# FP4 weight staging of a fused attention and FFN block: out of the first batch's stages into one pipelined stage of 68 items, with weights stored already transposed

## The edit

The pump and its calls inside the first batch element go. Ahead of the first batch element stands a loop of its own over the same 68 items, with three staging buffers, loads issued three items ahead on SyncE's and ScalarE's queues in turn, rounding instructions as wide as the item (1024 or 768 columns), and the last multiply of an item placed after the next item's rounding has been issued. TensorE then transposes the item block by block, ScalarE copies it out of PSUM, and it is stored in the layout in which the FFN reads it, in runs of 256 bytes. In every batch element, one plain DMA for each of the three weights takes the place of the 38 DMA transposes.

```diff
-    wg_d = nc.dram_tensor("wg_d", [I, D], BF16, kind="Internal").ap()
+    wg_d = nc.dram_tensor("wg_d", [128, NCD, I], BF16, kind="Internal").ap()
...
-        def pump_wq():
...
-            P.emit("sync", lambda e, win=win, r0=r0, p0=p0, plen=plen, stg=stg: e.dma_start(
-                out=stg, in_=win[r0:r0 + 128, p0:p0 + plen]),
-                waits=[(s_wq, s_wq.n), (s_ve, s_ve.n)], inc=(s_wq, 16))
-            P.wait("vector", [(s_wq, s_wq.n), (s_wq, wq_state["bfrd"][wp])])
-            for hh in range(0, plen, 512):
-                hl = min(512, plen - hh)
-                tok = quant_pre(stg[:, hh:hh + hl], WQ_U, WQ_M, WQ_QS, hl)
-                quant_deq(tok, stgb[:, hh:hh + hl], hl)
...
+        def wq_load(j):
+            win, wout, kind, c, p0, plen = wq_items[j]
+            sl = j % 3
+            sem = s_wl[sl]
+            stg = vf(W_STG[sl], plen)
+            P.emit("sync" if j % 2 == 0 else "scalar",
+                   lambda e, win=win, c=c, p0=p0, plen=plen, stg=stg: e.dma_start(
+                       out=stg, in_=win[c * 128:(c + 1) * 128, p0:p0 + plen]),
+                   waits=[(sem, sem.n), (s_ve, stg_free[sl])], inc=(sem, 16))
+            load_tok[j] = sem.n
+
+        def wq_flush(k):
+            win, wout, kind, c, p0, plen, tok = deq_pend[k]
+            wp = k % 2
+            g = plen // 128
+            stgb = vb(W_QBF[wp], plen)
+            ve_q = quant_deq(tok, stgb, plen, extra_pe_wait=stgb_rd[wp])
+            for t in range(g):
+                P.emit("tensor", lambda e, stgb=stgb, t=t: e.transpose(
+                    ps_t[:, t * 128:(t + 1) * 128], stgb[:, t * 128:(t + 1) * 128], idn[:]),
+                    waits=([(s_ve, ve_q), (s_ac, s_ac.n), (s_po, po_const)] if t == 0 else []),
+                    inc=((s_pe, 1) if t == g - 1 else None))
...
+            P.emit("scalar", lambda e, stg2=stg2, g=g: e.copy(stg2, ps_t[:, 0:g * 128]),
+                   waits=[(s_pe, s_pe.n)] + ([(ssem, store_tok[k - 2])] if k >= 2 else []),
+                   inc=(s_ac, 1))
...
+                P.emit("sync" if k % 2 == 0 else "scalar",
+                       lambda e, wout=wout, c=c, stg2=stg2: e.dma_start(
+                           out=wout[:, :, c * 128:(c + 1) * 128],
+                           in_=stg2.rearrange("p (c i) -> p c i", i=128)),
+                       waits=[(s_ac, ac_e), (ssem, ssem.n)], inc=(ssem, 16))
...
+        for k in range(NWQ):
+            win, wout, kind, c, p0, plen = wq_items[k]
+            sl = k % 3
+            P.wait("vector", [(s_wl[sl], load_tok[k])])
+            ve0 = s_ve.n
+            tok = quant_pre(vf(W_STG[sl], plen), W_U[k % 2], W_M[k % 2], W_QS[k % 2], plen)
+            stg_free[sl] = ve0 + 4
+            deq_pend[k] = (win, wout, kind, c, p0, plen, tok)
+            if k + 3 < NWQ:
+                wq_load(k + 3)
+            if k >= 1:
+                wq_flush(k - 1)
+        wq_flush(NWQ - 1)
...
         for b in range(NB):
             barrier()
...
-                if b == 0:
-                    pump_wq()
-                    pump_wq()
...
-            for c in range(NCD):
-                P.emit("sync", lambda e, c=c, wgq=wgq: e.dma_start_transpose(
-                    wgq[:, c, :], wg_d[:, c * 128:(c + 1) * 128]),
-                    waits=([(s_wq, ws_w), (s_w, s_w.n)] if c == 0 else []), inc=(s_w, 16))
...
+            P.emit("sync", lambda e, wgq=wgq: e.dma_start(out=wgq, in_=wg_d[:]),
+                   waits=[(s_ws2[0], ws_stageW2[0]), (s_ws2[1], ws_stageW2[1]),
+                          (s_w, s_w.n)], inc=(s_w, 16))
...
-            for it in range(NI):
-                P.emit("sync", lambda e, it=it, wdq=wdq: e.dma_start_transpose(
-                    wdq[:, it, :], wd_d[:, it * 128:(it + 1) * 128]),
...
+            P.emit("sync", lambda e, wdq=wdq: e.dma_start(out=wdq, in_=wd_d[:]),
```

More of the change, by code:

```diff
@@ L84, in build_core_program @@
     wo_d = nc.dram_tensor("wo_d", [128, NCD, D], BF16, kind="Internal").ap()
-    wg_d = nc.dram_tensor("wg_d", [I, D], BF16, kind="Internal").ap()
-    wu_d = nc.dram_tensor("wu_d", [I, D], BF16, kind="Internal").ap()
-    wd_d = nc.dram_tensor("wd_d", [D, I], BF16, kind="Internal").ap()
+    wg_d = nc.dram_tensor("wg_d", [128, NCD, I], BF16, kind="Internal").ap()
+    wu_d = nc.dram_tensor("wu_d", [128, NCD, I], BF16, kind="Internal").ap()
+    wd_d = nc.dram_tensor("wd_d", [128, NI, D], BF16, kind="Internal").ap()
     es = ExitStack()
@@ L170, in build_core_program @@
         STATS = [ln_base + 31488, ln_base + 31616]
[L172 to L181, removed]
+        wbase = F_WG
+        W_STG = [wbase, wbase + 4096, wbase + 8192]
+        W_QBF = [wbase + 12288, wbase + 14336]
+        W_U = [wbase + 16384, wbase + 20480]
+        W_M = [wbase + 24576, wbase + 28672]
+        W_ST2 = [wbase + 32768, wbase + 34816]
+        W_QS = [wbase + 36864, wbase + 37632]
+        assert W_QS[1] + 768 <= HEAP_BYTES, (wbase,)
         ps_a = es.enter_context(nc.psum_tensor("ps_a", [128, 1024], F32))
@@ L194, in build_core_program @@
         s_zg = [Sem(es, nc, "s_zg0"), Sem(es, nc, "s_zg1")]
-        s_wq = Sem(es, nc, "s_wq")
         s_st = Sem(es, nc, "s_st")
@@ L201, in build_core_program @@
         s_po = Sem(es, nc, "s_po")
-        ALL = (s_x, s_w, s_sc, s_sc2, s_zg[0], s_zg[1], s_wq, s_st, s_ws, s_pe,
-               s_ve, s_ac, s_po)
+        s_wl = [Sem(es, nc, "s_wl0"), Sem(es, nc, "s_wl1"), Sem(es, nc, "s_wl2")]
+        s_ws2 = [Sem(es, nc, "s_ws2a"), Sem(es, nc, "s_ws2b")]
+        ALL = (s_x, s_w, s_sc, s_sc2, s_zg[0], s_zg[1], s_st, s_ws, s_pe, s_ve, s_ac, s_po,
+               s_wl[0], s_wl[1], s_wl[2], s_ws2[0], s_ws2[1])
         P = Prog()
@@ L300, in build_core_program @@
         P.wait("vector", [(s_ws, ws_attnW)])
-        wq_chunks = []
+        wq_items = []
         for win, wout in ((wg_in, wg_d), (wu_in, wu_d)):
             for ic in range(NI):
-                wq_chunks.append((win, wout, ic * 128, 0, D))
+                wq_items.append((win, wout, "gu", ic, 0, D))
         for c in range(NCD):
-            for p0, plen in ((0, 1024), (1024, 1024), (2048, 768)):
-                wq_chunks.append((wd_in, wd_d, c * 128, p0, plen))
-        wq_state = {"i": 0, "bfrd": [0, 0]}
@@ L311, in pump_wq @@
-        def pump_wq():
[L312 to L316, removed]
-            wp = k % 2
-            stg = vf(WQ_STG, plen)
-            stgb = vb(WQ_BF[wp], plen)
-            P.emit("sync", lambda e, win=win, r0=r0, p0=p0, plen=plen, stg=stg: e.dma_start(
-                out=stg, in_=win[r0:r0 + 128, p0:p0 + plen]),
-                waits=[(s_wq, s_wq.n), (s_ve, s_ve.n)], inc=(s_wq, 16))
-            P.wait("vector", [(s_wq, s_wq.n), (s_wq, wq_state["bfrd"][wp])])
-            for hh in range(0, plen, 512):
-                hl = min(512, plen - hh)
-                tok = quant_pre(stg[:, hh:hh + hl], WQ_U, WQ_M, WQ_QS, hl)
-                quant_deq(tok, stgb[:, hh:hh + hl], hl)
[L328 to L332, removed]
@@ L334, in build_core_program @@
-        ws_stageW_v = [None]
-        def ws_stageW_final():
-            while wq_state["i"] < len(wq_chunks):
-                pump_wq()
-            if ws_stageW_v[0] is None:
-                ws_stageW_v[0] = s_wq.n
-            return ws_stageW_v[0]
+            for p0 in range(0, I, 1024):
+                wq_items.append((wd_in, wd_d, "wd", c, p0, min(1024, I - p0)))
+        NWQ = len(wq_items)
+        stg_free = [stg_rd[0], stg_rd[1], 0]
+        load_tok = [0] * NWQ
+        store_tok = [0] * NWQ
@@ new lines, in build_core_program @@
+        deq_pend = [None] * NWQ
+        def wq_load(j):
[8 more added lines that the diff above has]
+            load_tok[j] = sem.n
@@ new lines, in wq_flush @@
+        def wq_flush(k):
+            win, wout, kind, c, p0, plen, tok = deq_pend[k]
+            wp = k % 2
+            g = plen // 128
[6 more added lines that the diff above has]
+                    inc=((s_pe, 1) if t == g - 1 else None))
+            stgb_rd[wp] = s_pe.n
+            stg2 = vb(W_ST2[wp], plen)
+            ssem = s_ws2[wp]
+            P.emit("scalar", lambda e, stg2=stg2, g=g: e.copy(stg2, ps_t[:, 0:g * 128]),
+                   waits=[(s_pe, s_pe.n)] + ([(ssem, store_tok[k - 2])] if k >= 2 else []),
+                   inc=(s_ac, 1))
+            ac_e = s_ac.n
+            if kind == "gu":
+                P.emit("sync" if k % 2 == 0 else "scalar",
[3 more added lines that the diff above has]
+                       waits=[(s_ac, ac_e), (ssem, ssem.n)], inc=(ssem, 16))
+            else:
+                t0 = p0 // 128
+                P.emit("sync" if k % 2 == 0 else "scalar",
+                       lambda e, t0=t0, c=c, g=g, stg2=stg2: e.dma_start(
+                           out=wd_d[:, t0:t0 + g, c * 128:(c + 1) * 128],
+                           in_=stg2.rearrange("p (t i) -> p t i", i=128)),
+                       waits=[(s_ac, ac_e), (ssem, ssem.n)], inc=(ssem, 16))
```

(26 more changed lines are left out.)

## The program it belongs to

```python
xn = _layernorm(x, axis=-1)
x = x + attn(xn, WQ, WK, WV, WO) + ffn(xn, w_gate, w_up, w_down)

# attn: 16 heads of 64, causal softmax over 2048 tokens
# ffn, I = 2816:
def fp4_quant_dequant(x):                     # blocks of 16 along the last dim
    xb = x.reshape(shape[:-1] + (shape[-1] // 16, 16))
    scale = jnp.maximum(jnp.max(jnp.abs(xb), axis=-1, keepdims=True) / 6.0, 1e-12)
    xn = xb / scale
    idx = jnp.searchsorted(_MID, jnp.abs(xn))
    return (_GRID[idx] * jnp.sign(xn) * scale).reshape(shape)
def fp4_linear(x, w):
    return einsum('bsk,nk->bsn', fp4_quant_dequant(x), fp4_quant_dequant(w))
h = _silu(fp4_linear(x, w_gate)) * fp4_linear(x, w_up)
return fp4_linear(h, w_down)
```

## Where the time went without the edit

| | |
|---|---|
| median time (2 runs) | 9187.08 us (9152.26 to 9221.9) |
| the profiled execution: its time, and its span on the slowest core | 9166.66 us, 9165.1 us |
| spans of the 8 cores | 9110.9 to 9165.1 us |
| busy: PE, DVE, ACT, POOL | 5206.4, 3264.7, 2326.4, 2248.8 us |
| mean granted TensorE clock | 0.719 of full speed |
| stretch 168 to 2391 us, first batch element up to its output projection: PE, DVE busy | 625.1, 686.7 us of 2223 |
| stretch 3322 to 4346 us, the same stages of the second: PE, DVE busy | 625.6, 225.2 us of 1024 |
| stretch 2391 to 3322 us, projection and FFN of the first: PE, DVE busy | 675.4, 469.3 us of 931 |

### Its profile

One profiled execution on the slowest core, in us unless ns is written; L12 is line 12 of the kernel. 1 busy time (PEld: TensorE's weight loads), 2 busy tenths in 40 slices (PEclk: granted clock), 3 DMA queues, 4 the chain that ended last, 5 costly groups with the idle time before them and its releaser, 6 DMA issues.

```text
span 9165.1 us, 82072 instructions; the slowest of 8 cores (9110.9 to 9165.1 us)
## 1 busy us (share of the span) xinstructions
PE 5206.4 (57%) x20864; PEld 2106.5 (23%) x20864; DVE 3264.7 (36%) x5856; ACT 2326.4 (25%) x4044; POOL 2248.8 (25%) x2405
## 2 busy tenths in 40 slices
PE   0111302256677754766677737666777557666777
PEld 0000101011133322211233313111333222112333
DVE  1444433210146655000266552001466550002665
ACT  0111100145211123455011133552111234550111
POOL 0222222221024422111033321110244221110333
PEclk9555656566588876766788868666888767667888
DMA  4111111000320010000500010003200100005000
GB/s 137 36 36 37 36 41 44 29 8 1 66 78 35 35 55 21 10 1 10 121 35 35 35 49 16 1 1 66 78 35 35 55 21 10 1 10 121 35 35 35
DMA packets 354234, 355.00 MB, mean 39 GB/s; under 512 B 284032, under 2 KB 286080, under 8 KB 351616
## 3 DMA queue, kind: packets, MB, share of 16 engines
q1 hardware_dynamic: 352384, 347.66, 12.9%
q10 hardware_dynamic: 1408, 2.10, 0.1%
HBM read 186.65 MB, written 93.85 MB: 31 GB/s over the span
## 4 chain that ended last, share of the span: by engine, by line
PE 34%; DVE 27%; issue 10%; POOL 10%; ACT 9%; DMA 8%; DVEq 1%; POOLq 0%; ACTq 0%; SPq 0%
PE ps_c L584 10%; DVE heap L239 5%; ACT heap L571 4%; DVE heap L230 4%; DVE heap L261 4%; DVE heap L233 3%; PE ps_a L777 3%; POOL heap L578 3%; POOL heap L249 3%; PE ps_a L556 3%; POOL heap L251 3%; PE ps_c L680 3%; DVE heap L242 3%; PE ps_a L715 2%; DVE heap L797 2%
## 5 line engine op out<-in xcount | busy, mean ns | idle before, releaser
L249 POOL TENSOR_TENSOR heap<-heap 128x512 f32<-128x512 f32 (+1 forms) x648 | 877.7, 1355 | 4343.5 <-DVE heap L245 3517.4
L584 PE MATMUL ps_c<-heap 128*65 128x512 bf16 (+3 forms) x2560 | 1092.9, 464 | 1102.3 <-POOL heap L578 684.9
L597 DVE CAST heap<-ps_c 64x512 bf16<-64x512 f32 x256 | 174.9, 683 | 2540.4 <-PE ps_c L584 2519.2
L578 POOL TENSOR_TENSOR heap<-heap,tri 128x128 bf16<-128x128 bf16 x1024 | 437.0, 427 | 2270.4 <-ACT heap L571 2159.9
L571 ACT ACTIVATE heap<-ps_a 128x512 bf16<-128x512 f32 (+1 forms) x1280 | 640.4, 551 | 1064.4 <-PE ps_a L556 1024.4
L251 POOL TENSOR_TENSOR heap<-heap 128x512 f32<-128x512 f32 (+1 forms) x648 | 780.1, 1204 | 95.3 <-POOL heap L249 3.5
L584 PEld LDWEIGHTS ps_c<-heap 128*65 128x65 bf16 x2560 | 313.6, 122 | 1990.4 <-issue 1977.7
L827 PE MATMUL ps_c<-heap 128*128 128x512 bf16 x2816 | 717.4, 421 | 5.0 <-ACT heap L861 5.0
L261 DVE TENSOR_TENSOR heap<-heap 128x512 bf16<-128x512 f32 (+1 forms) x648 | 428.0, 661 | 670.5 <-POOL heap L251 669.2
L446 PE MATMUL ps_t<-idn,heap 128*128 128x128 bf16 x480 | 60.6, 306 | 1058.0 <-ACT heap L406 996.7
L571 ACT ACTIVATE heap<-ps_b 128x512 bf16<-128x512 f32 (+2 forms) x1280 | 590.5, 524 | 0.0
(11 more groups left out here) (72 smaller groups left out, 6021.6 us busy)
## 6 DMA issues: line engine op xcount, KB each, us to landing
heap<-x SPq DMA_DIRECT2D x128, 512.0 KB, 3.5
attn_scr<-heap SPq DMA_DIRECT2D x64, 512.0 KB, 2.6
heap<-attn_scr SPq DMA_DIRECT2D x64, 512.0 KB
out<-heap SPq DMA_DIRECT2D x64, 512.0 KB, 2.6
heap<-w_gate SPq DMA_DIRECT2D x22, 512.0 KB, 3.4
heap<-w_up SPq DMA_DIRECT2D x22, 512.0 KB, 3.5
heap<-wv_d SPq DMA_DIRECT2D x4, 2048.0 KB, 7.9
heap<-wq_d SPq DMA_DIRECT2D x4, 2048.0 KB, 12.5
```

The lines of the kernel that those rows point to most:

```text
L249: P.emit("gpsimd", lambda e: e.tensor_tensor(u, u, M, op=ALU.add), waits=[(s_ve, ve_m), (s_po, s_po.n)], inc=(s_po, 1))
L578: P.emit("gpsimd", lambda e, eb=eb: e.tensor_tensor(eb[:, 0:128], eb[:, 0:128], tri[:], op=ALU.mult), waits=[(s_ac, ac_exp), (s_po, s_po.n ...
L584: pr=pr, s_=s_, vst=vst, jm=jmax: e.matmul(pv[:, off:off + n], vst[:, j, pr * 2 + s_, 0:65], eb[:, 0:n], start=(j == 0), stop=(j == jm - 1)),
```

## Expected

Weight rounding in VectorE's and SyncE's queues was taken to bound the first batch element. 9187 - 1211 + 572 = 8548 us, or by pieces 168 + 572 + 4 x 1946 = 8524 us; taken as 8535 us, range 8440 to 8640.

## Measured

Faster: a run takes 6.1% less time than it did.

The changed kernel takes 8627.09 us (median of 11 runs, 8619.08 to 8690.94); beside it the kernel before took 9214.97 us (median of 10 runs, 9152.26 to 9261.25). The ratio is 0.9388, 95% interval 0.9356 to 0.942: 6.1% faster. The profiled execution took 8647.72 us, its cores 8582.6 to 8646.1 us.

What follows compares the result with a forecast made beforehand.

Steps and rivals of the forecast that it cites:

- main cause: First batch element: weight rounding in VectorE's and SyncE's queues bounds it, each item holding VectorE about 20 us.
- The cost taken off the first batch element: First batch element: it takes 3156.7 us, the next 1945.7 us; the pumped items' 1211 us on the path are removed.
- The new stage: Ahead of the first batch element: 68 unoverlapped items, 8.5 us per wide, 6.5 us per 768-column item, 562 us plus about 10.
- The rival: New stage: load, rounding, transpose, copy and store do not overlap, items stay at 20 us, total 9312 us; no separate chance.
- the DMA transposes that become plain loads: Every batch element, beside normalisation, output projection and first FFN tile: replacing the transposes was counted as nothing.

## Review

### Why the prediction was right in its main cause and 92 us short in its sum

The forecast was 8535 us, 8440 to 8640; the kernel took 8627 us.

**The main cause was named rightly: the weight rounding stopped being a serial chain.** Before, each of 68 weight items held VectorE for about 20 us; where the old chain runs alone, 6.0 us of them are waits for GpSimd and 5.9 us for the previous item's store and its own load. With three load buffers and the closing multiply (which ends an item's rounding) put behind the next item's preparation an item takes 8.50 us. That it is the chain and not the place is shown by the run that only moved the old chain ahead of the first batch element: 9319 us, 1.3% slower than before. The pipelined stage with the old layout and the old transposing reloads took 8544 us, so the staging alone carries all of the gain. Of the 19.9 - 8.5 = 11.4 us saved per item, the deferred multiply is 3.1 us (without it the kernel took 8832 us); the other 8.3 us are the early loads, the stores off the chain and the wider instructions, which no run separated.

**The cost taken off the first batch element, 1211 us, was right.** That element lasted 3156.7 us on core 5 and now lasts 1974.1 us, 1182.6 us less; the missing 28 us belong mostly to the reload below.

**The new stage, estimated at 572 us, came out right, in part by luck.** It moved the start of the first batch element by 577.5 us on core 5, and an item of 1024 columns takes the 8.50 us of the estimate. The estimate doubled a step read at 512 columns beside a working GpSimd (2 x 4.49 = 9.0 us), took off about half a microsecond for wider instructions, and counted nothing for the closing multiply, which was to fall under GpSimd's two passes. VectorE's timeline of the changed kernel, where L260 is the closing multiply and L229 opens the preparation:

```profile
297.96 1.22 DVE L260 TENSOR_TENSOR heap<-heap 128x1024 bf16<-128x1024 f32 x1
299.29 1.22 DVE L229 TENSOR_REDUCE heap<-heap 128x64 f32<-128x1024 f32 x1
...
302.20 2.75 DVE L238 TENSOR_TENSOR heap<-heap 128x1024 f32<-128x1024 f32 x1
...
306.46 1.22 DVE L260 TENSOR_TENSOR heap<-heap 128x1024 bf16<-128x1024 f32 x1
```

The preparation takes 306.46 - 299.29 = 7.17 us, 1.3 us less than estimated, and the closing multiply 299.29 - 297.96 = 1.33 us of VectorE's own time where the estimate had none; the two errors cancel. GpSimd does not set the pace: VectorE never waits for it (no idle time before L260 below), while GpSimd idles 89.7 us before 31 items. Right in the estimate was to read the step where GpSimd works beside VectorE: from instructions that nothing hinders it would have come to 8.50 - 2.15 = 6.35 us, where 2.15 us is what the rows below show to be lost beside GpSimd. VectorE's groups of the changed kernel, 300 to 560 us:

```profile
L238 DVE TENSOR_TENSOR heap<-heap 128x1024 f32<-128x1024 f32 x31 | 85.2, 2750 | 3.2
...
L260 DVE TENSOR_TENSOR heap<-heap 128x1024 bf16<-128x1024 f32 x30 | 36.6, 1219 | 0.0
L232 DVE TENSOR_SCALAR heap<-heap 128x64 f32<-128x64 f32 x31 | 25.7, 828 | 3.3
```

and GpSimd's:

```profile
L248 POOL TENSOR_TENSOR heap<-heap 128x1024 f32<-128x1024 f32 x31 | 96.9, 3125 | 89.7 <-DVE heap L244 89.7
L250 POOL TENSOR_TENSOR heap<-heap 128x1024 f32<-128x1024 f32 x31 | 72.4, 2337 | 4.5
```

With the two engines kept apart (the run without the deferral), the multiply of L238 took 1.23 us, the small scaling of L232 0.20 us and GpSimd's first pass 2.34 us; overlapped they show 2.75, 0.83 and 3.13 us. VectorE thus loses 1.52 + 0.63 = 2.15 us per item, 146 us over 68 items, which are inside the 8.5 us already. The Trainium skill, page "SBUF — State Buffer", section "Who interferes with whom", states that a VectorE instruction with two SBUF inputs contends with a GpSimd instruction that reads SBUF, and calls the port pair that they share an exclusive lock. The trace agrees, by VectorE's rows above and GpSimd's at the same time:

```profile
298.25 3.13 POOL L248 TENSOR_TENSOR heap<-heap 128x1024 f32<-128x1024 f32 x1 [2.88 <-DVE heap L244]
301.53 2.34 POOL L250 TENSOR_TENSOR heap<-heap 128x1024 f32<-128x1024 f32 x1
```

The multiply of L238 starts at 302.20 us, GpSimd's second pass runs from 301.53 to 303.87 us, and the multiply ends at 304.95 us, 1.08 us after the pass, nearly all of the 1.23 us that it takes alone. The other way round, GpSimd's first pass starts at 298.25 us while the closing multiply runs to 299.18 us, and it takes 3.13 us instead of 2.34.

**The rival did not come about.** The forecast named one way to end slower: transposes, copies and stores in 256-byte runs keep an item at 20 us. Leaving them out brought the end of the stage forward by 3 us; VectorE was never kept waiting by them.

**The step that failed is "the DMA transposes that become plain loads ... I count nothing for them".** The forecast put the reload of the rounded weights beside the normalisation and took it for hidden there. That term is +21.3 us per batch element, 85 us over four, nearly all of the 92 us. The reload did lie beside the normalisation, but the normalisation starts with the softmax sums going out to device memory and back, and those small transfers share the DMA engines with it. Beside the transposes, at 191 GB/s, the 128 KB write of the sums landed in 6.27 us; beside plain loads of 11.5 MB, at 381 GB/s, it took 19.18 us. The run that issues the plain reload only after the sums are back shows the cause: the write takes 1.73 us, the stretch from the load of the output weights to that of the down weights falls from 212.9 to 188.4 us, and in the profiled executions the time falls from 8647.7 to 8534.0 us and the mean span of the 8 cores from 8613.6 to 8511.8 us. The faster transfer made the kernel slower, because the transfer that it held up was the one on the path.

The two queues were different, the sums' on ScalarE and the reload's on SyncE. The Trainium skill, page "DMA: Bandwidth & Descriptors", section "Queues, rings and completion order", says that both are rings on the same 16 DMA engines, served in turn packet by packet. The trace agrees that a queue of its own does not keep a small transfer clear of a large one: 19.18 us beside the reload, 1.73 us without. Why the plain load holds it up more than the transposes do was not tried. The size of the packets is one difference. While the second write was on its way, first before (4358 to 4365 us) and then after (3756 to 3776 us), the reload being queue q1:

```profile
DMA packets 4902, 1.33 MB, mean 190 GB/s; under 512 B 4774, under 2 KB 4902, under 8 KB 4902
q1 hardware_dynamic: 4758, 1.20, 83.9%
```

```profile
DMA packets 331, 7.84 MB, mean 392 GB/s; under 512 B 32, under 2 KB 160, under 8 KB 160
q1 hardware_dynamic: 187, 7.70, 95.7%
```

The transposes went in packets of 1.20 MB / 4758 = 252 bytes, the plain loads in 331 - 160 = 171 packets of 45 KB. An estimate from these rows: at 392 GB/s over 16 engines a packet of 45 KB holds an engine for 1.8 us, and if each of the write's 128 packets of 1 KB, 8 to an engine, waited for one such packet, that would be 15 of the 17.5 us by which 19.18 exceeds 1.73. It does not account for the 4.5 us that the write lost beside the transposes, and no run changed the packet size alone.

### What to carry to other kernels

When work off the main path is pumped into the engines' in-order queues, read its cost as the step from one item to the next, and split that step into busy time and waits: moving a serial chain to another place gains nothing, breaking its waits does. Before counting a transfer as hidden because its own result is needed late, look for small transfers on the path in the same stretch: here the bulk load was better issued after the last of them had landed than as early as its buffer was free. And price a stage in which VectorE and GpSimd overlap from rows where both are working, not from rows of either alone.

### What was not expected of the hardware

A 128 KB write to device memory landed in 1.73 us with the DMA engines free, in 6.27 us beside DMA transposes and in 19.18 us beside plain loads on another queue, although the plain loads move the same bytes in fewer and larger packets. And TensorE's transposes, ScalarE's copies and stores in runs of 256 bytes, 68 items of them, cost 3 us when they stood behind a VectorE that needed 8.5 us per item.
